# Down biases on their own semaphore, pair 1 with plain fp32 products, weight splits one slot further ahead, and TensorE's plain fp32 pieces side by side

**Trace summary.** How to read it: one execution, slowest core, us unless ns; L and a number is a source line. 1 busy time by engine, 2 the same in 40 slices (tenths; PEclk the granted TensorE clock), 3 DMA queues, 4 the chain that set the end, 5 groups by cost and what they waited for, 6 DMA issues and landing times.

```text
span 890.1 us, 19014 instructions
## 1 busy us (share of the span) xinstructions
PE 873.3 (98%) x5578; PEld 787.6 (88%) x5578; DVE 632.7 (71%) x1330; ACT 469.2 (53%) x1008; POOL 105.8 (12%) x144
## 2 busy tenths in 40 slices
PE   7898999999999999999999999999999999999998
PEld 5786989999999999999999999998999999999897
DVE  4889868577676867768577686857867686776721
ACT  3486555546455454645555555464555555554432
POOL 1111100111110011100111110011110111110100
PEclk8999999999999999999999999999999999999999
DMA  8985345453634536354453734545354453633300
GB/s 263 338 240 153 98 143 150 132 152 112 181 114 136 164 112 188 100 161 140 127 143 114 195 106 139 152 122 178 100 169 137 124 158 105 201 105 104 107 1 24
DMA packets 150544, 126.66 MB, mean 142 GB/s; under 512 B 17336, under 2 KB 118328, under 8 KB 150524
## 3 DMA queue, kind: packets, MB, share of 16 engines
q1 hardware_dynamic: 150088, 126.35, 47.8%
q10 hardware_dynamic: 436, 0.08, 0.0%
HBM read 102.26 MB, written 8.39 MB: 124 GB/s over the span
## 4 chain that ended last, share of the span: by engine, by line
PE 92%; DVE 5%; issue 1%; DMA 1%; ACT 1%; ACTq 0%; SPq 0%; POOL 0%; DVEq 0%
PE h_ps L932 40%; PE acc L949 38%; PE turn L964 3%; PE sc L1054 2%; PE wide L981 1%; PE sc L975 1%; PE wide L989 1%; PE wide L993 1%; PE wide L991 1%; PE turn L989 1%; PE turn L981 1%; PE turn L991 1%; DMA db_sb<-in_db 1%; PE turn L993 1%; PE sc L960 1%
## 5 line engine op out<-in xcount | busy, mean ns | idle before, releaser
L493 ACT ACTIVATE h_hi<-h_ps,cols 128x256 fp32r<-128x256 f32 x192 | 91.4, 476 | 295.8 <-PE h_ps L932 295.8
L727 DVE TENSOR_TENSOR h_lo<-h_ps,h_hi 128x256 fp32r<-128x256 f32 x256 | 108.1, 422 | 177.8 <-ACT h_ps L495 175.6
L949 PE MATMUL acc<-w2e_hi,h_hi 128*128 128x512 f32 x512 | 213.1, 416 | 0.6 <-DVE h_lo L727 0.2
L949 PE MATMUL acc<-w2e_lo,h_hi 128*128 128x512 f32 x512 | 201.3, 393 | 0.0
L949 PE MATMUL acc<-w2e_hi,h_lo 128*128 128x512 f32 x512 | 200.4, 391 | 0.0
L932 PEld LDWEIGHTS h_ps<-x3T_hi,w_hi 128*128 128x128 f32 x1024 | 155.1, 189 | 26.3 <-DVE w_lo L684 6.8
L932 PE MATMUL h_ps<-x3T_hi,w_hi 128*128 128x256 f32 x1024 | 163.8, 282 | 4.1 <-DVE w_lo L684 4.0
L932 PE MATMUL h_ps<-x3T_lo,w_hi 128*128 128x256 f32 x1024 | 164.5, 283 | 0.0
L932 PE MATMUL h_ps<-x3T_hi,w_lo 128*128 128x256 f32 x1024 | 164.3, 283 | 0.0
L495 ACT ACTIVATE h_ps<-h_ps,cols 128x256 f32<-128x256 f32 x256 | 114.7, 448 | 56.3 <-PE h_ps L932 49.9
L932 PEld LDWEIGHTS h_ps<-x3T_lo,w_hi 128*128 128x128 f32 x1024 | 141.0, 191 | 0.0
(11 more groups left out here) (149 smaller groups left out, 1028.8 us busy)
## 6 DMA issues: line engine op xcount, KB each, us to landing
w2e_raw<-in_we SPq DMA_DIRECT2D x256, 128.0 KB, 2.2
scratch<-xt SPq DMA_DIRECT2D x60, 224.0 KB, 3.4
xt<-in_x SPq DMA_DIRECT2D x16, 512.0 KB, 3.4
out_x<-res SPq DMA_DIRECT2D x32, 256.0 KB, 2.1
dw_sb<-in_dw SPq DMA_DIRECT2D x31, 256.0 KB, 3.4
lnb_sb<-in_lnb SPq DMA_DIRECT2D x31, 256.0 KB, 4.4
uw_sb<-in_uw SPq DMA_DIRECT2D x31, 256.0 KB, 4.6
ub_sb<-in_ub SPq DMA_DIRECT2D x31, 256.0 KB, 3.7
```

Source lines behind the costliest of these rows:

```text
L493: act.activation(h_hi[:, t % 2, :], h_slot(t), ACT.Gelu, bias=b1_sb[:, t:t + 1]).then_inc(hi_by_act, 1)
L727: dve.tensor_tensor(h_lo[:, t % 2, :], h_slot(t), h_hi[:, t % 2, :].bitcast(F32), ALU.subtract).then_inc(h_lo_made, 1)
L949: last = pe.matmul(acc[j][:, :], v[:, t % 2, j * P:(j + 1) * P], w[:, t, cols], start=(t == 0 and i == 0), stop=(t == HC - 1 and i == 2))
```

**Old kernel.**

- median of 3 runs: 891.75 us (891.72 to 892.15)
- profiled execution: 892.13 us, span 890.1 us
- TensorE matmul busy: 873.3 us (98%)
- VectorE / ScalarE busy: 632.7 us (71%) / 469.2 us (53%)
- chain that ended last: PE 92%, DVE 5%, DMA 1%
- granted TensorE clock, 40 slices: 8 tenths in the first, then 9

**Task.**

```python
# x: 32 sequences of 128 tokens x 512
x = x + L0(x)   # pooling: softmax over masked scores of tanh(x W1 + b1) v, times x, over the count
x = x + L1(x)   # adapter chosen per sequence: relu(x Wd + bd) Wu + bu + x, layer norm, gain, bias
x = x + L2(x)   # zX * lap_x(x) + zY * lap_y(x) + zR * x * (1 - x), reflected edges
x = x + L3(x)   # h = gelu(x W1 + b1), 512 -> 2048; [h W2 + b2 (384 cols), h We[e] + be[e] (128 cols)]
```

**Modification.** Down weights and down biases (db) each get their own semaphores. The opening loads indices first and the down weights ahead of the first shared weights. In step 0 the front of pair 1 uses plain fp32 for pool and up, with no operand splits; the counts of the splits shift accordingly, and step 1 leaves the hardware loop. In step 0 weights are split one slot further ahead. The first projection of a pair moves from slot 2 to 1 and the second from 5 to 4, beside the other plain pieces; the mixed projection (z) gets its own slots 6 and 7; both transposes of x3 stand together after the last but one output piece, and ScalarE copies xT ahead of the first turned half.

```diff
@@ -27,16 +27,17 @@


-STEADY = dict(split_x=(1, 3), u=(2, 5), pt=(4, 6), pool=(5, 7), up=(7, 9), norm=(8, 10), q=(9, 11), react=(11, 13),
+STEADY = dict(split_x=(1, 3), u=(1, 4), pt=(4, 6), z=(6, 7), pool=(5, 7), up=(7, 9), norm=(8, 10), q=(9, 11), react=(11, 13),
               mix=(12, 14))
-LOADS = dict(down=(3, 6), lnb=(6, 9), up=(6, 9), ub=(8, 10), gain=(9, 11), shift=(9, 11), xT=7, x=14)
+LOADS = dict(down=(2, 5), lnb=(6, 9), up=(6, 9), ub=(8, 10), gain=(9, 11), shift=(9, 11), xT=7, x=14)
 RES_AT = 2
+SPLIT_FROM = 2
 SPLIT_L0_AT = 6
 HI_FROM = 4
...
 LOAD_EXPERTS, SPLIT_EXPERTS = 3, 6

-LATE_LOAD = {0: 5, 3: 6, 5: 7}
+LATE_LOAD = {0: 5, 1: 6, 4: 7}

 MANY = 112
...
@@ -242,8 +244,9 @@
             def load_down(e, j, k):
                 sp.dma_start(adapter(k)[0], dw[bass.ds(e, 1)].rearrange("a (c p) n -> p (a c) n", p=P)).then_inc(dw_in[j], 16)
-                need(sp, z_made, k - 1)
-                sp.dma_start(db_sb[:, j:j + 1], db[bass.ds(e, 1)].rearrange("a (p o) -> p (a o)", o=1)).then_inc(dw_in[j], 16)
+
+            def load_down_bias(e, j, k):
+                sp.dma_start(db_sb[:, j:j + 1], db[bass.ds(e, 1)].rearrange("a (p o) -> p (a o)", o=1)).then_inc(db_in[j], 16)

             def load_up(e, j, k):
@@ -301,11 +304,16 @@
                     sp.wait_ge(u_done, k)
                     load_down(e, j, k)
+                    sp.wait_ge(z_made, k - 1)
+                    load_down_bias(e, j, k)
                 if t == LOADS["lnb"][at]:
                     sp.wait_ge(base_made, k)
                     load_norm_bias(e, j, k)
                 if t == LOADS["up"][at]:
-                    sp.wait_ge(wide_lo_made[1 - j], 2 * (s - 1 + j))
+                    if isinstance(s, int) and s + j <= SPLIT_FROM:
+                        sp.wait_ge(up_done, k)
+                    else:
+                        sp.wait_ge(wide_lo_made[1 - j], 2 * (s + j - SPLIT_FROM))
                     load_up(e, j, k)
                 if t == LOADS["ub"][at]:
@@ -320,12 +328,14 @@
                     sp.dma_start(xT_v[:, half_c, :], xT[half_rows, 0:TOK].rearrange("(c p) n -> p c n", p=P)).then_inc(hid_in[h], 16)
                 load_x(0)
-                load_shared(0)
                 sp.wait_ge(idx_in, 32)
                 e = [index(0, 0)]
...
                 e.append(index(0, 1))
                 load_down(e[1], 1, 1)
+                load_shared(0)
+                for j in range(2):
+                    load_down_bias(e[j], j, j)
                 es = [index(1, j) for j in range(2)]
                 for j in range(2):
@@ -341,6 +351,8 @@
                 sp.wait_ge(u_done, 2)
                 load_down(e[2], 0, 2)
+                sp.wait_ge(z_made, 1)
+                load_down_bias(e[2], 0, 2)
                 load_xT(1)
                 load_weights(2, es)
...
@@ -537,12 +550,17 @@
                 k = 2 * s + j
                 act.wait_ge(zT_done, k + 1)
-                act.wait_ge(dw_in[j], 32 * (s + 1))
+                act.wait_ge(db_in[j], 16 * (s + 1))
                 act.activation(zT_of[0], zT_of[0], ACT.Relu, bias=db_sb[:, j:j + 1]).then_inc(z_made, 1)
                 act.wait_ge(z_made, k + 1)
...
                 act.copy(side_hi[j][:, :], zT_of[0]).then_inc(side_hi_made[j], 1)

+            def plain_bottleneck(s, j, source):
+                act.wait_ge(zT_done, 2 * s + j + 1)
+                act.wait_ge(db_in[j], 16 * (s + 1))
+                act.activation(th_of(j), source, ACT.Relu, bias=db_sb[:, j:j + 1]).then_inc(z_made, 1)
+
             def reaction(s, j):

@@ -561,10 +579,10 @@

             def opening():
+                act.dma_start(idx[:, 0, :], prof).then_inc(idx_in, 16)
+                act.dma_start(idx[:, 1, :], expert).then_inc(idx_in, 16)
                 act.dma_start(cols[:, :], cols_src).then_inc(cols_in, 16)
                 act.dma_start(pt_i, pt.rearrange("a n -> (a n)").partition_broadcast(P)).then_inc(pt_in, 16)
-                act.dma_start(idx[:, 0, :], prof).then_inc(idx_in, 16)
-                act.dma_start(idx[:, 1, :], expert).then_inc(idx_in, 16)
                 act.dma_start(zxyr[:, :, :].rearrange("p a n -> p (a n)"),
                               zXYR.rearrange("a n -> (a n)").partition_broadcast(P)).then_inc(z_in, 16)
@@ -579,9 +597,7 @@
                     copy_weights(0, j, at_of[j])
                 for j in range(2):
-                    act.wait_ge(zT_done, j + 1)
-                    act.wait_ge(dw_in[j], 32)
-                    act.activation(th_of(j), zT_of[j], ACT.Relu, bias=db_sb[:, j:j + 1]).then_inc(z_made, 1)
+                    plain_bottleneck(0, j, zT_of[j])
                 split_weights_hi(1)
                 act.wait_ge(tab, TAB_OPS)
@@ -589,6 +605,7 @@
                 split_turned(0, 0)
                 split_turned(0, 1)
+                split_weights_hi(3)

             def step(p, front):
@@ -603,34 +620,38 @@
                         exponentials(s)
                     for j in range(2 if front else 0):
-                        if t == STEADY["split_x"][j]:
+                        if t == STEADY["split_x"][j] and not first:
                             split_x(s, j)
                         if t == STEADY["u"][j]:
...
                         if t == STEADY["pt"][j]:
                             copy_weights(s, j, at_of[0])
-                            round_weights(s, j)
-                        if t == STEADY["pool"][j]:
+                            if not first:
+                                round_weights(s, j)
+                        if t == STEADY["z"][j] and first:
+                            plain_bottleneck(s, j, zT_of[0])
+                        if t == STEADY["z"][j] and not first:
                             bottleneck(s, j)
+                        if t == STEADY["pool"][j] and not first:
                             split_up(s, j)
                         if t == STEADY["q"][j]:
                             reaction(s, j)
-                    if first and t + 3 < HC:
-                        split_weights_hi(t + 3)
+                    if first and t + 4 < HC:
+                        split_weights_hi(t + 4)
                     if experts_at(t, SPLIT_EXPERTS):
                         ahead, c = experts_at(t, SPLIT_EXPERTS)
                         if (ahead and front) or not (ahead or first):
                             split_experts_hi(p + ahead, c)
-                if front:
-                    split_turned(s, 0)
                 if more:
                     split_xT(s + 1)
                 if front:
+                    split_turned(s, 0)
                     split_turned(s, 1)

             opening()
             step(0, True)
-            with nc.scalar.Fori(1, NPAIR - 2) as p:
+            step(1, True)
+            with nc.scalar.Fori(2, NPAIR - 2) as p:
                 step(p, True)
             step(NPAIR - 2, True)
@@ -851,8 +872,9 @@
                 for j in range(2):
                     split_turned(0, j)
-                split_w1_lo(1)
-                split_w2_lo(1)
+                for w in (1, 2):
+                    split_w1_lo(w)
+                    split_w2_lo(w)

             def step(p, front):
@@ -875,16 +897,18 @@
                     for j in range(2 if front else 0):
                         k = 2 * s + j
-                        if t == STEADY["split_x"][j]:
-                            split_wide_lo(xt[:, j, :], j, 2 * s - 1)
-                        if t == STEADY["pt"][j]:
-                            split_side_lo(small[:, :], j, 2 * s - 1)
+                        if t == STEADY["split_x"][j] and not first:
+                            split_wide_lo(xt[:, j, :], j, 2 * (s - SPLIT_FROM) + 1)
+                        if t == STEADY["pt"][j] and not first:
+                            split_side_lo(small[:, :], j, 2 * (s - SPLIT_FROM) + 1)
                         if t == STEADY["up"][j]:
                             moments(s, j)
                         if t == STEADY["pool"][j]:
                             base(s, j)
-                            split_side_lo(zT_of[0], j, 2 * s)
-                            split_wide_lo(adapter(k)[1], j, 2 * s)
+                        if t == STEADY["pool"][j] and not first:
+                            split_wide_lo(adapter(k)[1], j, 2 * (s - SPLIT_FROM) + 2)
+                        if t == STEADY["z"][j] and not first:
+                            split_side_lo(zT_of[0], j, 2 * (s - SPLIT_FROM) + 2)
                         if t == STEADY["norm"][j]:
                             normalise(s, j)
...
@@ -992,6 +1017,17 @@
                 pe.matmul(dst, side_lo[j][:, :], wide_hi[j], start=False, stop=True, skip_group_check=not first).then_inc(done, 1)

+            def plain_pool(s, j):
+                pe.wait_ge(at_made, 2 * s + j + 1)
+                pe.wait_ge(x_in, 16 * (s + 1))
+                pe.matmul(x1_of[j], prob[:, j, :], xt[:, j, :], start=True, stop=True).then_inc(pool_done, 1)
+
+            def plain_up(s, j):
```

(62 more changed lines are left out.)

**After the run.** The edit cost 0.57% of the run time.

The kernel became slower: 896.87 us, median of 4 runs (896.07 to 897.54), against 891.74 us, ratio 1.0057 with the 95% interval 1.0045 to 1.0069. The profiled execution took 896.07 us (span 894.0); it is the fastest of the four.

What follows compares the result with a forecast made beforehand. TensorE, busy 98% of the span, was taken to bound the kernel. First-step waits -4, plain products +0.7, opening -2.2 and merges -0.5 sum to -6.0 us, so 885.8 us, range 882.5 to 889.3.

Steps and rivals of the forecast that it cites:

- three places: Gains forecast: about 4 us from waits in the first step, 2.2 in the opening, 0.5 from merging plain pieces.
- The way to slower: End of a pair: TensorE waits 0.5 us before the next pair's first matmul in 15 pairs, +7.5 us; slower had chance 0.05.
- Grouping plain fp32 pieces: TensorE's list: some 45 merges of plain pieces give 0.5 us, as entering and leaving a group is almost free.
- Taking back 4 of the 7 us of step 0: First step: an estimated 7 us lost to VectorE's list; dropping pair 1's operand splits and splitting weights earlier regains about 4.
- The four plain products: First step, pair 1: four plain fp32 products of 512 columns replace three fast ones each, estimated at +0.7 us.
- 2.2 us from the opening: Opening: earlier index and down loads, with the bias off the wait, give about 2.2 of the 2.6 us wait.
- softmax and the first weight chunk limit: Opening: after about 2.2 of the 2.6 us is gained, softmax and the first weight chunk set the limit.

**Why the prediction was wrong.**

It forecast 885.8 us, a gain of 6.0 us from three places; the kernel took 896.87 us, 5.1 more than before. Between the two profiled executions (+3.9 us) the sum is -1.18 in the opening, -0.08 in step 0 and +5.19 in steps 1 to 14. Against the forecast that is 5.7 us of error in the repeated steps, 3.2 in step 0 and 1.0 in the opening; the remaining 1.2 us lie between profiles and medians. Even without the loss in the repeated steps the gain would have been 1.3 us and not 6.0.

- **The main cause, missed in the sum: ScalarE's order in every repeated step.** The prediction's sum gave the repeated steps -0.5 us and had no term for a loss there: this is the step that failed most. Two of ScalarE's instructions had come to stand ahead of work that TensorE waits for. Copying xT (1.05 us) ahead of the first transposed half leaves VectorE idle for 0.66 us and ends its chain 0.19 us later, so slot 0 takes 3.11 us in place of 2.91. The copy of the first projection, moved into slot 1, delays slot 2's gelu by 0.16 us, so slot 3 takes 3.02 in place of 2.84. A steady step takes 53.53 us in place of 53.16. With the order at the pair's end put back alone the kernel took 894.46 us, with that copy alone put behind the gelu 894.86 us, and with both 892.89 us and 53.17 us a step.
- **The way to slower named half of this cause and gave it too small a chance.** The prediction said that both groups of transposes now stand together, that ScalarE copies xT ahead of both halves, and that TensorE might wait 0.5 us a pair before the next pair's first matmul; it gave a slower kernel a chance of 0.05. ScalarE's copy of xT is right. The place of the transposes has next to no part in it (with them taken apart again slot 0 took 3.08 us, against 3.11), and TensorE does not wait at the first matmul: what comes late is the low half of xT, which VectorE makes last and which the attention product reads, and it costs 0.20 us a pair. The slack decides this. Before the change the low half of xT was ready at 470.08 and read at 470.19, and h_lo of slot 2 was ready at 479.96 and read at 480.08. The readers start 0.10 and 0.06 us behind the end of what they wait for even when they do wait, so no more than 0.01 and 0.06 us of slack was left. The second delay, of the projection's copy, was not seen at all.
- **Grouping plain fp32 pieces: right that it is worth nearly nothing.** The prediction gave 0.5 us for 45 merges of plain fp32 pieces in TensorE's list. Slots 1 and 2 together took 6.98 us before and 6.97 after, slots 4 to 7 14.92 and 14.94, and the slot with the transposes 5.09 and 5.07. With the transposes taken apart again but ScalarE's order kept, slot 0 stayed at 3.08 us, so the loss does not come from the grouping.
- **Taking back 4 of the 7 us of step 0: failed.** The step took 60.64 us in place of 60.72. The four plain products cost 0.65 us against the steady slots (estimated 0.7), so that term holds. Slots 8 to 15 gained 1.55 us. Slots 0 to 7 lost 1.47: slot 3 waits 1.65 us for h_lo, whose gelu stands behind pair 1's exponentials on ScalarE, and slot 4 waits 0.5 us for down weights. These are issued at 45.8 us, behind 1.1 MB of weights that the change loads sooner, and are wanted one slot sooner. With both orders put back, the kernel took 892.89 us; with VectorE's splits put back one slot besides, waits for w_lo of 2.9 us came back, those for h_lo fell from 4.5 to 1.1, and the time was 892.48 us, not apart from it. So late in the step TensorE waits for VectorE's list as a whole, and not for how far ahead the weights are split: this is the step of the prediction that failed here. That ScalarE's order holds slot 3 early on is read from the trace; no run changed that order, and with VectorE's splits later the wait in slot 3 fell only from 1.49 to 1.14 us.
- **2.2 us from the opening: half of it, 1.18.** The down bias no longer holds the first projection, which starts at 11.57 us in place of 13.20. But the second half of xT came later (its products start at 9.27, not 8.11), probably because the down weights are now issued sooner behind it, at 4.3 and 5.4 us in place of 6.1 and 8.0; no run tested this. ScalarE's first weight copy waits 1.65 us for its load, which holds the next product back by 1.92 us. That softmax and the first weight chunk limit was foreseen; the late xT was not. The clock may have a part too, which the prediction did not price: before, TensorE stood 2.63 us for the bias and then had a granted clock of 0.51 from 12 to 18 us (the lower level, 1.2 GHz), while the profile after shows 1.00 throughout. In the profile of the kernel with only the order at the pair's end put back, the clock was 0.50 from 18 to 21 us and step 0 began at 36.78 us; in the six other profiles with the change's opening it began at 34.37 to 35.05. Earlier lows cost nothing there: with both orders put back the clock was 0.54 and 0.50 from 9 to 15 us, and step 0 began at 34.98.

Open: the median moved 1.2 us more than the profiled executions, and the kernel with both orders put back still took 1.2 us more than before while its profiled span was 0.3 us shorter. The wait for down weights in slot 4 was 0, 0.5, 1.1, 1.7, 2.1 and 2.7 us in six profiles of kernels that load alike there. With the late loads put back besides the two orders, that wait was gone and the runs spread over 2.6 us in place of 5.8, but the median was 893.89 us, as a wait of 3.08 us for the norm bias came elsewhere. The clock may have a part too: the slowest run with both orders put back, 897.1 us, had the lowest mean granted clock of the ten, 0.992. That these make up the rest is likely, but not shown.

**What to carry to other kernels.**

When one engine is busy all the time, the slack of each operand it takes decides what a reordering costs: read how long ahead of its reader each chain ends, less what a reader needs to start after a wait (0.06 to 0.10 us here), and not whether a wait stands in the page. A matmul that is moved takes its eviction along, and on ScalarE's list that can land in front of a gelu; move the two separately. In a stage where the DMA engines are full, an earlier load of one thing is a later load of another.

**What the runs showed of the hardware.**

- A short wait of TensorE cost more than its length. After the change the output piece of slot 3 starts 0.08 us late (481.68 against 481.60), and its second product follows after 0.34 us, where it was 0.27 before the change (480.08, 480.35) and is 0.23 in slot 2 (478.78, 479.01); the slot is 0.18 us longer than before. In slot 0 a start 0.16 us late goes with a slot 0.20 us longer.
- A longer gap can cost clock too. In the run with both orders put back and VectorE's splits later, TensorE stood 2.73 us for the down weights in slot 4 and the granted clock of the next 6 us was 0.72, so partly the lower level of 1.2 GHz. Slot 4 took 7.99 us where the steady one takes 3.83, 4.2 us more for a wait of 2.7:

```profile
48.00:54.00 6.00, 2.74 (x18) 2.00 (x17) 5.86 (x12) 2.18 (x5) 0.33 (x1) 1.00 1.02 275
54.00:60.00 6.00, 6.00 (x29) 5.13 (x29) 0.00 (x0) 1.87 (x4) 0.00 (x0) 0.72 0.71 230
```

The two rows are of the run with the clock loss. Their columns are the stretch, its length, the busy time of PE, PEld, DVE, ACT and POOL with the number of instructions, the granted clock, the DMA share and GB/s. The first row, which holds the wait, also shows the DMA engines full (1.02). A gap does not always do this: with only the projection's copy put behind the gelu, the wait there was 2.1 us, the clock stayed at 1.00 until 58 us and the slot took 6.16 us.

- Changing ScalarE's table (ACT_TABLE_LOAD) takes 1.28 us, once in slot 1 and once in slot 2 of each step, and the gelu starts 0.02 us after it (478.96 + 1.28, then 480.26). The second lies in the chain that slot 3 waits for. The Trainium skill, page "ScalarE: Activation LUTs", section "What ACT_TABLE_LOAD costs", gives about 1283 ns for the load, which this trace agrees with, and about 1380 ns of drain for each switch; the rows here show no such time around the load, and the measurement decides.
